# The second sequence's opening rows normalised in full, the opening transposed tile by tile, filler matmuls dropped, and all queues in a new order

## The chip, the cores and the metric

One Trainium2 chip, eight cores, one launch of the same program on each. Every core computes two sequences of 256 tokens by 128 channels with no traffic between cores. The time is the device time of the slowest core in microseconds (us).

## The reference, cut to what matters

```python
def pattention(x, K, V):                       # token-parameter attention, N = 128 or 512 keys
    a = softmax(EMB ** -0.5 * einsum('btc,nc->btn', x, K))
    return einsum('btn,nc->btc', a, V)

x  = layernorm(x_in)
h  = layer_norm(x)
q, k, v = pattention(h, qK, qV), pattention(h, kK, kV), pattention(h, vK, vV)
o  = causal_sdpa(q, k, v)                      # 16 heads of 8 channels, 256 tokens
x  = pattention(o, pK, pV) + x                 # "proj"
x  = pattention(layer_norm(x), fK, fV) + x     # "mix", 512 keys
x1 = x_in + layernorm(x)
Wq = clip(round(W / (mean(abs(W)) + eps)), -1, 1)
out = x1 + layernorm(relu(layernorm(x1) @ Wq1.T + b1) @ Wq2.T + b2)
```

## The kernel before, in words

The two sequences of a core are called A and B, each of two tiles (t = 0 and 1) of 128 tokens. Everything is float32 on 128 partitions. PSUM has eight banks, four named a to d for each sequence in the opening, and from the attention on one pool of eight that a written list (USES) hands out.

Each engine runs a list of pieces written out by hand in the program (in_order, one list for each of SyncE, GpSimd, ScalarE, VectorE, TensorE); an engine takes its pieces strictly in that order, and a piece that waits holds up all that stand behind it on that engine.

- **Opening.** VectorE takes mean and variance of the rows (qkv_stats, L633 and L636), subtracts the mean (qkv_ln, L769) and leaves the division by the deviation to later: the rows are transposed (qkv_ln_T, L840), copied out by ScalarE (qkv_lnT), multiplied with 384 keys (qkv_logits, L881), and the deviation comes in as the scale and in the bias of the exponential (qkv_bias L654, qkv_exp L509). GpSimd computes the inverse deviation (qkv_rstd, L408 and L412) and clears a tile for v (clear_v, L401). Then the probabilities are normalised (qk_prob, L666), transposed, and multiplied with V (k, q, v: L895, L900, L914). k and q are split into a high part (ScalarE) and a low part (VectorE, L679 and L684), and three transfers for each sequence lay them out as strips (stack_high on ScalarE's queue, L483; stack_low on SyncE's, L322).
- **Attention.** Row pass: scores for four heads at a time in a bank (row, L963), after a matmul that lays the causal mask (row_mask_first, L952); VectorE takes the negated maximum of each bank (attn_max, L700, 12 for each sequence). The maxima are transposed (max_T, L971), copied by ScalarE and moved into the strips by a small transfer (move_max, L338). Column pass: scores again, transposed (col_mask_first L980, col L992), ScalarE exponentials (attn_exp, L539), and the product with v (pv, L1013).
- **Tail**, tile by tile: proj, mix, and the feed-forward block (z_T, up L1095, down L1104 and L1109), with layer norms on VectorE whose inverse deviations come from GpSimd. The feed-forward weights are quantised on GpSimd (quantize, 10.6 us of it in all), once a threshold is known: ScalarE sums the magnitudes (weight_sums), TensorE adds over partitions (L871), VectorE makes the threshold (weight_threshold, L622 and L625).
- **Matmuls without a use** keep TensorE occupied: ten at the start (warm, L847), eight in the opening (fill_opening, L851), and six pairs in banks of the pool (fill0, fill4, fill7, fill6, fill3, fill2: L857). A float32 matmul shows as two records in the profile.

Of the kernel before, what the change touches and what calls it, by code (L numbers as in the profile page):

```python
# [8 lines left out]
ALU = mybir.AluOpType  # L9
# [3 lines left out]
P = 128  # L13
# [32 lines left out]
def build_block(nc, x, KT, V, pfKT, pfV, W, b, out):  # L46
# [10 lines left out]
    NS, _, NT, C = x.shape  # L57
# [15 lines left out]
    with ExitStack() as ctx:  # L73
# [60 lines left out]
        def sequence(n):  # L134
# [88 lines left out]
            s.act_ln = track("act_ln", ["lnT"])  # L223
# [33 lines left out]
                (A, "fill0", (1,)), (A, "fill4", (0,)), (A, "row0", (3, 1, 2, 0)), (A, "row1", (5, 6, 4, 7)),  # L257
                (A, "keys", (3,)), (A, "fill7", (1,)), (A, "max_T0", (2,)), (A, "row2", (1, 0, 3, 5)),
                (A, "fill6", (2,)), (A, "col0", (6, 2, 4, 7)), (B, "row0", (1, 0, 6, 3)), (A, "max_T1", (2,)),
                (B, "row1", (5, 4, 7, 2)), (A, "out0", (1,)), (A, "col1", (0, 6, 1, 3)), (A, "att_T:0", (5,)),  # L260
                (A, "col2", (4, 0, 6, 7)), (B, "row2", (1, 2, 3, 5)), (A, "out1", (4,)), (B, "max_T0", (0,)),
                (A, "o_T:0", (6,)), (B, "col0", (1, 7, 2, 0)), (A, "logits:0", (6,)), (B, "max_T1", (3,)),
                (A, "prob_T:0", (5,)), (A, "att_T:1", (6,)), (A, "fill3", (3,)), (A, "out:0", (4,)), (A, "sums", (5,)),
                (A, "o_T:1", (1,)), (B, "col1", (3, 7, 6, 2)), (B, "out0", (0,)), (B, "col2", (4, 5, 1, 3)),
                (A, "logits:1", (7,)), (A, "ln_T:0", (6,)), (B, "att_T:0", (2,)), (A, "prob_T:1", (0,)),
                (A, "mix_logits:0", (6,)), (B, "o_T:0", (7,)), (A, "out:1", (4,)), (B, "out1", (2,)),
                (A, "ln_T:1", (5,)), (B, "logits:0", (0,)), (B, "att_T:1", (1,)), (A, "mix_logits:1", (3,)),
                (B, "o_T:1", (4,)), (B, "prob_T:0", (6,)), (A, "mix_prob_T0:0", (7,)), (A, "mix_prob_T1:0", (2,)),
                (B, "logits:1", (5,)), (B, "out:0", (0,)), (A, "mix_out:0", (1,)), (B, "prob_T:1", (4,)),
                (B, "ln_T:0", (6,)), (B, "out:1", (7,)), (B, "mix_logits:0", (2,)), (A, "mix_prob_T0:1", (5,)),  # L270
                (A, "mix_prob_T1:1", (0,)), (B, "ln_T:1", (4,)), (A, "mix_out:1", (3,)), (B, "mix_logits:1", (6,)),
                (B, "mix_prob_T0:0", (1,)), (B, "mix_prob_T1:0", (7,)), (B, "mix_out:0", (5,)), (A, "z_T:0", (0,)),
                (B, "mix_prob_T0:1", (4,)), (B, "mix_prob_T1:1", (2,)), (A, "up01:0", (3,)), (A, "up23:0", (1,)),
                (B, "mix_out:1", (7,)), (A, "z_T:1", (6,)), (A, "down:0", (0,)), (A, "up01:1", (4,)),
                (A, "up23:1", (5,)), (B, "z_T:0", (2,)), (A, "down:1", (3,)), (B, "up01:0", (6,)), (B, "z_T:1", (1,)),
                (B, "up23:0", (7,)), (B, "up01:1", (4,)), (B, "up23:1", (5,)), (B, "down:0", (2,)), (B, "down:1", (1,)),
                (A, "fill2", (0,))]
# [20 lines left out]
        WARM = 10  # L298
# [5 lines left out]
        def _(sp):  # L304
# [36 lines left out]
            def store(s, t):  # L341
# [19 lines left out]
        def _(pool):  # L361
# [92 lines left out]
            def ffn_rstd(s, t):  # L454
# [16 lines left out]
        def _(act):  # L471
# [30 lines left out]
            def qkv_lnT(s):  # L502
                act.wait_ge(*s.pe_qkv.at("ln_T"))
                copy(s.hT[:], s.a[:, 0:T], scale=SCALE).then_inc(*s.act_ln.done("lnT"))

            def qkv_exp(s, t, name):
                act.wait_ge(*s.dve_bias.at(f"bias{t}"))
                i, done = "qkv".index(name), (s.act_q, s.act_k, s.act_v)["qkv".index(name)].done
                nc.scalar.activation(s.q_exp[:, t, i, :], (s.b, s.c)[t][:, i * NP:(i + 1) * NP], ACT.Exp,  # L509
                                     bias=s.q_bias[:, t, i:i + 1], scale=s.q_rstd[:, 1, t:t + 1],  # L510
                                     accum_out=s.q_sum[:, t, i:i + 1])\
                    .then_inc(*done(f"exp{t}"))
# [65 lines left out]
            def ffn_relu(s, t, a):  # L578
# [8 lines left out]
                (load_x, B), (clear_strips, B), (qkv_lnT, A), (qkv_lnT, B), (qkv_exp, A, 0, 'q'), (qkv_exp, A, 0, 'k'),  # L587
                (qkv_exp, A, 1, 'q'), (qkv_exp, A, 1, 'k'), (qkv_exp, A, 0, 'v'), (qkv_exp, A, 1, 'v'),
                (qkv_exp, B, 0, 'q'), (k_prob_T, A), (q_prob_T, A), (qkv_exp, B, 0, 'k'), (k_high, A), (q_high, A),
                (qkv_exp, B, 1, 'q'), (qkv_exp, B, 1, 'k'), (qkv_exp, B, 0, 'v'), (qkv_exp, B, 1, 'v'), (stack_high, A),  # L590
                (k_prob_T, B), (q_prob_T, B), (k_high, B), (q_high, B), (stack_high, B), (centre_keys,), (max_T, A, 0),
                (attn_exp, A, 0), (max_T, A, 1), (weight_sums,), (attn_out, A, 0), (attn_exp, A, 1), (attn_exp, A, 2),
                (max_T, B, 0), (proj_o_T, A, 0), (proj_exp, A, 0), (max_T, B, 1), (attn_out, A, 1), (attn_exp, B, 0),
                (proj_o_T, A, 1), (attn_exp, B, 1), (attn_out, B, 0), (mix_lnT, A, 0), (proj_exp, A, 1),
                (attn_exp, B, 2), (mix_exp, A, 0), (proj_o_T, B, 0), (attn_out, B, 1), (mix_lnT, A, 1),
# [582 lines left out]
```

## Time and profile before

| | |
|---|---|
| median of the three timed runs | 73.44 us (73.34 to 73.97) |
| the profiled execution's own time | 73.42 us |
| its span, slowest core (core 3) | 71.6 us |
| spans of the eight cores | 70.0 to 71.6 us |
| busy on core 3 | PE 65.2, DVE 51.1, ACT 43.7, POOL 30.1 us |

PE is TensorE's matmul stream, PEld its weight loads, DVE is VectorE, ACT ScalarE, POOL GpSimd, SP SyncE; a q after a name means the engine's instruction queue. The span runs from the first to the last instruction of a core, and 1.8 us of the profiled time lie around it. Busy counts include time in which a matmul is only on its way through the pipeline.

### The profile page before, as it was taken

The numbers are of one execution on the slowest core, as the hardware profiler recorded it, in microseconds if no ns is written. First come the engines' busy times: TensorE is split into PE (matmuls) and PEld (weight loads), VectorE is DVE, ScalarE is ACT, GpSimd is POOL, SyncE is SP. The second block draws the span as 40 slices with busy tenths as digits, with TensorE's granted clock in tenths as the row PEclk, the third lists the DMA queues.
The fourth block names the chain that finished last, engine by engine and source line by source line (L and its number), as shares of the span: only waits on it lengthen the run. The fifth ranks groups of instructions, "written<-read, shape, count | busy, mean of one in ns | idle before, by whom it ended". The sixth has DMA issues, their size and how long they took to land.

```text
span 71.6 us, 1899 instructions; the slowest of 8 cores (70.0 to 71.6 us)
## 1 busy us (share of the span) xinstructions
PE 65.2 (91%) x668; PEld 49.7 (69%) x668; DVE 51.1 (71%) x165; ACT 43.7 (61%) x126; POOL 30.1 (42%) x56
## 2 busy tenths in 40 slices
PE   4999996999999999989999999999889899999910
PEld 4999575867655546737678865958647689899900
DVE  4890499693799997993945516847999998764660
ACT  3942299995304089498639999765745785539100
POOL 5879799100000000000000599999994263343230
PEclk9999999999999999999999999999999999999999
DMA  0979920029066000000000000000000000001021
GB/s 4 249 152 258 293 93 14 0 88 344 21 226 212 10 0 0 14 0 0 0 14 5 0 5 0 9 0 0 0 0 0 0 9 0 0 0 35 6 71 39
DMA packets 3481, 3.89 MB, mean 54 GB/s; under 512 B 464, under 2 KB 2832, under 8 KB 3472
## 3 DMA queue, kind: packets, MB, share of 16 engines
q1 hardware_dynamic: 2784, 3.12, 14.4%
q10 hardware_dynamic: 688, 0.66, 2.8%
q8 instruction: 5, 0.08, 0.4%
q14 instruction: 4, 0.03, 0.2%
HBM read 1.90 MB, written 0.26 MB: 30 GB/s over the span
## 4 chain that ended last, share of the span: by engine, by line
PE 71%; DVE 18%; issue 3%; ACT 2%; POOLq 1%; POOL 1%; DVEq 0%
DVE a_nmax L700 8%; PE bank_d L847 6%; PE bank_a L1013 4%; PE bank_c L1061 4%; PE bank_b L840 3%; PE bank_a L840 3%; PE bank_d L1077 3%; PE bank_c L1013 3%; PE bank_c L840 2%; PE bank_d L851 2%; PE bank_b L963 2%; PE bank_a L980 2%; PE bank_b L1095 2%; DVE q_nmax L647 2%; PE bank_a L895 2%
## 5 line engine op out<-in xcount | busy, mean ns | idle before, releaser
L441 POOL TENSOR_TENSOR p_rstd<-p_mv,power 128x1 f32<-128x1 f32 x4 | 2.2, 562 | 27.4 <-DVE p_mv L739 27.4
L700 DVE TENSOR_REDUCE a_nmax<-bank_b 128x2 f32<-128x512 f32 (+1 forms) x8 | 5.5, 686 | 1.7 <-PE bank_d L963 1.7
L539 ACT ACTIVATE probs<-bank_c 128x512 f32<-128x512 f32 x7 | 4.0, 601 | 2.8 <-PE bank_d L992 2.8
L847 PE MATMUL bank_d<-ones 128*128 128x128 f32 x20 | 4.6, 429 | 1.0 <-DVE ones L613 1.0
L847 PEld LDWEIGHTS bank_d<-ones 128*128 128x128 f32 x20 | 4.3, 331 | 1.0 <-DVE ones L613 1.0
L539 ACT ACTIVATE probs<-bank_a 128x512 f32<-128x512 f32 x6 | 3.5, 600 | 1.1 <-PE bank_b L992 0.8
L539 ACT ACTIVATE probs<-bank_d 128x512 f32<-128x512 f32 x7 | 4.1, 607 | 0.0
L700 DVE TENSOR_REDUCE a_nmax<-bank_d 128x2 f32<-128x512 f32 (+1 forms) x6 | 4.1, 683 | 0.0
L992 PE MATMUL bank_d<-strips 32*128 32x128 f32 x28 | 4.1, 286 | 0.0
L451 POOL TENSOR_TENSOR z_rstd<-z_mv,power 128x1 f32<-128x1 f32 x4 | 2.2, 542 | 4.5 <-DVE z_mv L788 4.5
L431 POOL TENSOR_SCALAR W_neg<-W_sb,W_nthr 128x512 f32<-128x512 f32 x2 | 4.0, 2009 | 0.0
L433 POOL TENSOR_SCALAR W_pos<-W_sb,W_thr 128x512 f32<-128x512 f32 x2 | 4.0, 1999 | 0.0
L456 POOL TENSOR_TENSOR u_rstd<-u_mv,power 128x1 f32<-128x1 f32 x4 | 2.1, 544 | 3.7 <-DVE u_mv L798 3.7
L992 PE MATMUL bank_c<-strips 32*128 32x128 f32 x28 | 3.7, 287 | 0.0
L992 PE MATMUL bank_a<-strips 32*128 32x128 f32 x24 | 3.5, 285 | 0.0
L700 DVE TENSOR_REDUCE a_nmax<-bank_a 128x2 f32<-128x512 f32 (+1 forms) x5 | 3.4, 683 | 0.0
L700 DVE TENSOR_REDUCE a_nmax<-bank_c 128x2 f32<-128x512 f32 (+1 forms) x5 | 3.4, 682 | 0.0
L963 PE MATMUL bank_b<-strips 32*128 32x256 f32 (+1 forms) x20 | 3.3, 310 | 0.0
L963 PE MATMUL bank_d<-strips 32*128 32x128 f32 (+1 forms) x16 | 3.3, 306 | 0.0
L992 PEld LDWEIGHTS bank_d<-strips 32*128 32x128 f32 x28 | 3.2, 184 | 0.1
L1013 PE MATMUL bank_a<-probs,v_head 128*32 128x128 f32 x96 | 3.2, 276 | 0.0
L992 PEld LDWEIGHTS bank_a<-strips 32*128 32x128 f32 x24 | 2.7, 184 | 0.6 <-issue 0.5
(283 smaller groups left out, 230.3 us busy)
## 6 DMA issues: line engine op xcount, KB each, us to landing
strips<-kq_parts SPq DMA_DIRECT2D x4, 256.0 KB, 3.3
W_sb<-in_W SPq DMA_DIRECT2D x1, 512.0 KB, 6.7
strips<-kq_parts ACTq DMA_DIRECT2D x2, 256.0 KB, 2.5
pfV_sb<-in_pfV SPq DMA_DIRECT2D x1, 320.0 KB, 6.4
pfKT_sb<-in_pfKT SPq DMA_DIRECT2D x1, 256.0 KB, 5.6
out<-x_out SPq DMA_DIRECT2D x4, 64.0 KB, 1.6
KT_sb<-in_KT SPq DMA_DIRECT2D x1, 192.0 KB, 3.4
V_sb<-in_V SPq DMA_DIRECT2D x1, 192.0 KB, 6.0
```

The source lines that it names most:

```text
L431: nc.gpsimd.tensor_scalar(W_neg[:, i, :], W_sb[:, i, :], W_nthr[:, i:i + 1], 1.0, ALU.is_lt, ALU.mult)\
L433: nc.gpsimd.tensor_scalar(W_pos[:, i, :], W_sb[:, i, :], W_thr[:, i:i + 1], 1.0, ALU.is_gt, ALU.mult)\
L441: nc.gpsimd.tensor_tensor(s.p_rstd[:, t:t + 1], s.p_mv[:, t, 1:2], power[:, 0:1], ALU.pow)\
L451: nc.gpsimd.tensor_tensor(s.z_rstd[:, t:t + 1], s.z_mv[:, t, 1:2], power[:, 0:1], ALU.pow)\
L539: nc.scalar.activation(dst, bank_of(s, f"col{u}", g)[:].rearrange("p (a b) -> p a b", a=G), ACT.Exp)\
L700: nc.vector.tensor_reduce(s.a_nmax[:, t, g, js[0]:js[-1] + 1], bank_of(s, f"row{u}", g)[:].rearrange("p (a b) -> p a b", a=len(js)), axis= ...
L840: last = nc.tensor.transpose(bank_[:, i * P:(i + 1) * P], src, ident[:])
L847: mm(A.d[:, 0:P], ones[:], ones[:], start=True, stop=True)
L963: last = mm(bank_of(s, f"row{u}", g)[:, n * keys:(n + 1) * keys], strip[:, 1, t * P:(t + 1) * P], strip[:, 0, 0:keys], start=False, stop=j ...
L992: last = mm(bank_of(s, f"col{u}", g)[:, j * P:(j + 1) * P], strip[:, 0, keys * P:(keys + 1) * P], strip[:, 1, t * P:(t + 1) * P], start=j ...
L1013: last = mm(bank_of(s, f"out{t}")[32 * g:32 * g + 32, half * P:(half + 1) * P], v_rows[:, keys, at:at + 32], probs, start=(j, keys) == (0, ...
L1061: mm(tail_bank(s, t, "mix_logits")[:], s.fT[:, tile(t)], fKT_centred[:], start=True, stop=True)\
```

## The change

Named parts:

- **B's opening rows are normalised in full.** VectorE subtracts the mean and multiplies with the inverse deviation in one instruction, so it waits for GpSimd there; B's exponentials take scale 1 and the negated maximum itself as bias. (The bias instruction of B stays in the list, unused by them.) A is as before. keep_x1 of B starts from x_in.
- **Opening transposed tile by tile.** Each tile has its own transpose, into the bank that its logits will use, its own copy (128 columns) and its own semaphore step.
- **No fillers in the pool's banks**, WARM 8 in place of 10, four opening fillers in place of eight.
- **New orders** on all five engines and new banks; among them: B's statistics ahead of A's; on SyncE the 512 KB weights third and the biases last; stack_high of B behind max_T of A and centre_keys on ScalarE; v ahead of k and q for B; weight_sums and the threshold in the attention in place of the tail, and quantize with them; max_T of B's second tile ahead of A's last pv; the tail's transposes and matmuls rearranged.

```diff
-            s.pe_qkv = track("pe_qkv", ["ln_T", "logits0", "logits1"])
+            s.pe_qkv = track("pe_qkv", ["ln_T0", "ln_T1", "logits0", "logits1"])
...
-            s.act_ln = track("act_ln", ["lnT"])
+            s.act_ln = track("act_ln", ["lnT0", "lnT1"])
...
-        WARM = 10
+        WARM = 8
...
             def keep_x1(s, t):
-                pool.wait_ge(*s.dve_ln.at(f"ln{t}"))
                 pool.wait_ge(*s.pool_x1.at("rstd"))
-                nc.gpsimd.tensor_scalar(s.x1[:, t, :], s.h_ln[:, t, :], s.q_rstd[:, 0, t:t + 1], 1.0, ALU.mult, ALU.mult).then_inc(*s.pool_x1.done(f"x1_{t}"))
+                if s is B:
+                    nc.gpsimd.tensor_scalar(s.x1[:, t, :], s.x_in[:, t, :], s.q_mv[:, t, 0:1], s.q_rstd[:, 0, t:t + 1],
+                                            ALU.subtract, ALU.mult).then_inc(*s.pool_x1.done(f"x1_{t}"))
...
-                (qkv_rstd, A), (clear_v, A), (qkv_rstd, B), (x1_rstd, A), (x1_rstd, B), (clear_v, B), (keep_x1, B, 0),
-                (keep_x1, B, 1), (make_centring,), (keep_x1, A, 0), (proj_rstd, A, 0), (keep_x1, A, 1), (quantize, 0),
...
+                (qkv_rstd, B), (qkv_rstd, A), (x1_rstd, A), (clear_v, A), (x1_rstd, B), (make_centring,),
+                (keep_x1, A, 0), (keep_x1, A, 1), (clear_v, B), (quantize, 0), (quantize, 1), (keep_x1, B, 0),
...
-            def qkv_lnT(s):
-                act.wait_ge(*s.pe_qkv.at("ln_T"))
-                copy(s.hT[:], s.a[:, 0:T], scale=SCALE).then_inc(*s.act_ln.done("lnT"))
+            def qkv_lnT(s, t):
+                act.wait_ge(*s.pe_qkv.at(f"ln_T{t}"))
+                copy(s.hT[:, t * P:(t + 1) * P], (s.b, s.c)[t][:, 0:P], scale=SCALE)\
+                    .then_inc(*s.act_ln.done(f"lnT{t}"))
...
-                act.wait_ge(*s.dve_bias.at(f"bias{t}"))
+                if s is B:
+                    act.wait_ge(*s.dve_nmax.at(f"max{t}"))
+                    bias, scale = s.q_nmax, 1.0
+                else:
+                    act.wait_ge(*s.dve_bias.at(f"bias{t}"))
+                    bias, scale = s.q_bias, s.q_rstd[:, 1, t:t + 1]
...
-                (load_x, B), (clear_strips, B), (qkv_lnT, A), (qkv_lnT, B), (qkv_exp, A, 0, 'q'), (qkv_exp, A, 0, 'k'),
...
+                (load_x, B), (clear_strips, B), (qkv_lnT, A, 0), (qkv_lnT, A, 1), (qkv_lnT, B, 0), (qkv_exp, A, 0, 'q'),
+                (qkv_exp, A, 0, 'k'), (qkv_lnT, B, 1), (qkv_exp, A, 1, 'q'), (qkv_exp, A, 1, 'k'), (qkv_exp, B, 0, 'q'),
...
+                (max_T, A, 0), (centre_keys,), (stack_high, B), (weight_sums,), (attn_exp, A, 0), (max_T, A, 1),
...
                 dve.wait_ge(*pool_prep.at("eps1"))
+                if s is B:
+                    dve.wait_ge(*s.pool_ln.at("rstd"))
                 for t in range(NT):
                     dve.wait_ge(*s.dve_ln.at(f"mv{t}"))
-                    centre(s.h_ln[:, t, :], s.x_in[:, t, :], s.q_mv, t).then_inc(*s.dve_ln.done(f"ln{t}"))
+                    if s is B:
+                        normalise(s.h_ln[:, t, :], s.x_in[:, t, :], s.q_mv, s.q_rstd[:, 1, :], t)\
+                            .then_inc(*s.dve_ln.done(f"ln{t}"))
...
-                (make_ones,), (clear_strips, A), (qkv_stats, A), (qkv_ln, A), (qkv_stats, B), (qkv_ln, B),
...
+                (make_ones,), (clear_strips, A), (qkv_stats, B), (qkv_stats, A), (qkv_ln, A), (qkv_ln, B),
...
+                (v_rsum, A), (v_prob_T, A), (qk_rsum, B, 0), (qkv_max, B, 1), (k_low, A), (q_low, A), (v_out, A),
...
+                (attn_max, A, 2), (attn_max, B, 0), (weight_threshold,), (attn_max, B, 1), (proj_o, A, 0),
...
-            def qkv_ln_T(s):
+            def qkv_ln_T(s, t):
                 pe.wait_ge(*pool_prep.at("ident"))
-                pe.wait_ge(*s.dve_ln.at("ln1"))
-                transposes(s.a, [s.h_ln[:, t, :] for t in range(NT)]).then_inc(*s.pe_qkv.done("ln_T"))
+                pe.wait_ge(*s.dve_ln.at(f"ln{t}"))
+                nc.tensor.transpose((s.b, s.c)[t][:, 0:P], s.h_ln[:, t, :], ident[:])\
+                    .then_inc(*s.pe_qkv.done(f"ln_T{t}"))
...
-                (warm,), (qkv_ln_T, A), (fill_opening, A), (fill_opening, A), (fill_opening, A), (qkv_logits, A, 0),
-                (qkv_ln_T, B), (qkv_logits, A, 1), (qkv_logits, B, 0), (qkv_logits, B, 1), (fill_opening, A),
...
+                (warm,), (qkv_ln_T, A, 0), (qkv_ln_T, A, 1), (fill_opening, A),
+                (qkv_logits, A, 0), (qkv_logits, A, 1), (qkv_ln_T, B, 0), (fill_opening, A), (qkv_ln_T, B, 1),
+                (qkv_logits, B, 0), (qkv_logits, B, 1), (fill_opening, A), (fill_opening, A), (k_prob_T, A),
+                (q_prob_T, A), (v_prob_T, A), (k, A), (q, A), (v, A), (row_mask_first, A, 0), (v_prob_T, B),
+                (k_prob_T, B), (q_prob_T, B), (v, B), (k, B), (q, B), (row, A, 0), (row_mask_first, A, 1), (row, A, 1),
...
+                (max_T, B, 1), (pv, A, 2), (col, B, 0), (proj_prob_T, A, 0), (att_T, A, 1), (proj_out, A, 0),
...
+                (mix_logits, B, 1), (mix_prob_T, B, 0, 0), (mix_prob_T, B, 0, 1), (z_T, A, 0), (mix_out, B, 0),
+                (up, A, 0, 0), (mix_prob_T, B, 1, 0), (mix_prob_T, B, 1, 1), (up, A, 0, 1), (z_T, A, 1),
+                (mix_out, B, 1), (up, A, 1, 0), (down, A, 0), (up, A, 1, 1), (z_T, B, 0), (down, A, 1), (up, B, 0, 0),
+                (up, B, 0, 1), (z_T, B, 1), (down, B, 0), (up, B, 1, 0), (up, B, 1, 1), (down, B, 1)])
```

## Rows read from the trace of the kernel before

**Rows 1.** Spans of two of the eight cores and their mean granted TensorE clock.
```profile
core 3: 71.6 us, clock 1.000
core 4: 70.0 us, clock 0.992
```
**Rows 2.** Core 3, one stage: length, busy PE PEld DVE ACT POOL, granted clock.
```profile
37.00:44.50 7.50, 7.50 (x115) 5.56 (x107) 3.18 (x14) 6.97 (x18) 4.25 (x4) 1.00 0.01 2
```
**Rows 3.** Core 3, chain that ended last: start, length, engine, tile, line.
```profile
1.04 4.64 PE bank_d L847 x20
...
6.11 1.20 PE bank_d L851 x6
...
14.29 0.45 PE bank_b L857 x4
...
27.29 3.68 DVE a_nmax L700 x6
...
38.44 0.45 PE bank_d L857 x4
...
39.11 0.12 PE bank_b L871 x2
```
**Rows 4.** Core 4, timeline: warm-up, third bias of the opening, first attention maximum.
```profile
1.04 3.93 PE L847 MATMUL bank_d<-ones 128*128 128x128 f32 x20 [1.04 <-DVE ones L613]
...
9.01 0.23 DVE L654 TENSOR_SCALAR q_bias<-q_nmax,q_rstd 128x3 f32<-128x3 f32 x1
...
17.91 0.68 DVE L700 TENSOR_REDUCE a_nmax<-bank_d 128x4 f32<-128x512 f32 x1
```
**Rows 5.** Core 3, VectorE in the opening, timeline.
```profile
3.21 0.49 DVE L633 BATCH_NORM_STATS2 q_stats<-x_in 128x6 f32<-128x128 f32 x2
...
3.89 0.48 DVE L769 TENSOR_SCALAR h_ln<-x_in,q_mv 128x128 f32<-128x128 f32 x2
...
10.32 0.94 DVE L654 TENSOR_SCALAR q_bias<-q_nmax,q_rstd 128x3 f32<-128x3 f32 x1
...
13.86 0.42 DVE L679 TENSOR_TENSOR kq_parts<-bank_a,kq_parts 128x256 fp32r<-128x256 f32 x1 [0.57 <-ACT kq_parts L473]
...
19.46 0.68 DVE L700 TENSOR_REDUCE a_nmax<-bank_d 128x4 f32<-128x512 f32 x1
```
**Rows 6.** Core 3, ScalarE and GpSimd in the opening, timeline.
```profile
8.92 0.46 ACT L509 ACTIVATE q_exp<-bank_b,q_bias,q_rstd 128x128 f32<-128x128 f32 x1 [0.33 <-DVE q_bias L654]
...
10.29 0.95 POOL L401 MEMSET v_head<- 128x1024 f32 x1
```
**Rows 7.** Core 3, timeline: TensorE awaits strips; B's stack_high; A's first maxima sent.
```profile
18.50 0.18 PEld L963 LDWEIGHTS bank_d<-strips 32*128 32x128 f32 x1 [0.33 <-DMA strips<-kq_parts]
...
19.09 0.60 ACTq L483 DMA_DIRECT2D strips<-kq_parts  x1
...
22.60 0.64 SPq L338 DMA_DIRECT2D strips<-nmaxT  x1
```
**Rows 8.** Core 3, transfers: queue, issues, KB each, us from issue to landing.
```profile
strips<-kq_parts SPq DMA_DIRECT2D x4, 256.0 KB, 3.3
strips<-kq_parts ACTq DMA_DIRECT2D x2, 256.0 KB, 2.5
```
**Rows 9.** Core 3, middle, timeline: last maximum, threshold, B's last attention exponential.
```profile
35.57 0.68 DVE L700 TENSOR_REDUCE a_nmax<-bank_b 128x2 f32<-128x512 f32 x1
...
40.09 0.12 DVE L622 TENSOR_SCALAR W_thr<-bank_b 128x2 f32<-128x2 f32 x1
...
40.24 0.17 DVE L625 TENSOR_SCALAR W_nthr<-W_thr 128x2 f32<-128x2 f32 x1
...
44.66 0.62 ACT L539 ACTIVATE probs<-bank_d 128x512 f32<-128x512 f32 x1
```
**Rows 10.** Core 3, tail, timeline: A's second normalised tile, the last matmuls.
```profile
58.74 0.34 DVE L628 TENSOR_SCALAR z_ln<-x,z_mv,z_rstd 128x128 f32<-128x128 f32 x1
...
66.84 1.06 PE L1109 MATMUL bank_b<-W_q,hidden 128*128 128x128 f32 x8
```

More of the change, by code:

```diff
@@ L256, in build_block @@
         USES = [
[L257 to L276, printed above, removed]
@@ L277, in build_block @@
-                (A, "fill2", (0,))]
+                (A, "row0", (1, 0, 3, 2)), (A, "row1", (5, 6, 4, 7)), (A, "keys", (1,)), (A, "max_T0", (0,)),
+                (A, "row2", (3, 2, 5, 0)), (A, "col0", (1, 6, 4, 7)), (B, "row0", (3, 2, 1, 5)), (A, "max_T1", (6,)),
+                (A, "out0", (0,)), (B, "row1", (4, 7, 6, 3)), (A, "sums", (2,)), (A, "col1", (0, 1, 5, 2)),
+                (A, "att_T:0", (4,)), (A, "col2", (0, 7, 1, 6)), (B, "row2", (5, 3, 2, 4)), (A, "out1", (0,)),
+                (B, "max_T0", (7,)), (A, "o_T:0", (1,)), (B, "col0", (5, 6, 3, 7)), (A, "logits:0", (1,)),
@@ new lines, in build_block @@
+                (B, "max_T1", (2,)), (A, "prob_T:0", (4,)), (A, "att_T:1", (1,)), (A, "out:0", (2,)),
+                (B, "col1", (0, 4, 5, 6)), (A, "o_T:1", (1,)), (A, "ln_T:0", (3,)), (B, "out0", (2,)),
+                (A, "logits:1", (7,)), (B, "col2", (1, 0, 4, 5)), (A, "prob_T:1", (6,)), (B, "att_T:0", (7,)),
+                (A, "mix_logits:0", (2,)), (A, "out:1", (3,)), (B, "o_T:0", (6,)), (B, "out1", (1,)),
+                (A, "ln_T:1", (0,)), (B, "logits:0", (7,)), (B, "att_T:1", (4,)), (A, "mix_logits:1", (5,)),
@@ new lines, in build_block @@
+                (B, "o_T:1", (6,)), (B, "prob_T:0", (3,)), (A, "mix_prob_T0:0", (2,)), (A, "mix_prob_T1:0", (1,)),
+                (B, "logits:1", (0,)), (B, "out:0", (7,)), (A, "mix_out:0", (4,)), (B, "prob_T:1", (6,)),
+                (B, "ln_T:0", (3,)), (B, "out:1", (2,)), (B, "mix_logits:0", (1,)), (A, "mix_prob_T0:1", (0,)),
+                (B, "ln_T:1", (7,)), (A, "mix_prob_T1:1", (6,)), (A, "mix_out:1", (3,)), (B, "mix_logits:1", (4,)),
+                (B, "mix_prob_T0:0", (5,)), (B, "mix_prob_T1:0", (2,)), (A, "z_T:0", (0,)), (B, "mix_out:0", (6,)),
@@ L586, in _ @@
             in_order([
-                (load_x, B), (clear_strips, B), (qkv_lnT, A), (qkv_lnT, B), (qkv_exp, A, 0, 'q'), (qkv_exp, A, 0, 'k'),
[L588 to L595, printed above, removed]
-                (proj_exp, B, 0), (proj_o_T, B, 1), (mix_prob_T, A, 0, 0), (mix_prob_T, A, 0, 1), (proj_exp, B, 1),
@@ new lines, in _ @@
+                (k_prob_T, B), (q_prob_T, B), (v, B), (k, B), (q, B), (row, A, 0), (row_mask_first, A, 1), (row, A, 1),
+                (centre_keys,), (max_T, A, 0), (row_mask_first, A, 2), (row, A, 2), (col_mask_first, A, 0), (col, A, 0),
+                (row_mask_first, B, 0), (row, B, 0), (max_T, A, 1), (pv, A, 0), (row_mask_first, B, 1), (weight_sums,),
+                (row, B, 1), (col, A, 1), (att_T, A, 0), (col_mask_first, A, 2), (col, A, 2), (row_mask_first, B, 2),
+                (row, B, 2), (pv, A, 1), (max_T, B, 0), (o_T, A, 0), (col_mask_first, B, 0), (proj_logits, A, 0),
```

108 lines of the change are left out of this document (54 added, 54 removed).

## The prediction, as it was written before the result was known

> **What bounds the kernel now.** I read the spans first: core 3 is the slowest with 71.6 us, core 4 needs only 70.0 [rows 1], and the slowest core is the metric, so the sums go by core 3. Its profiled time is 73.42 us, that is 1.8 us around the span, and stands at the median of the runs (73.44). Then the chain that ended last, in order of time [rows 3]. It has three regimes. Up to 19.46, where VectorE begins its first attention maximum [rows 5], it goes from engine to engine. From there to about 31 it is VectorE's train of maxima, 24 at 0.6 us from start to start, of which the chain names six in a row [rows 3]; the train's last one ends at 36.25 [rows 9]. From about 31 to 67.9 [rows 10] the chain is mostly TensorE's. The reader should not take that as a proof that TensorE alone bounds there: between 37.0 and 44.5 ScalarE is busy for 6.97 of 7.50 us as well [rows 2], so two engines are full.
>
> Core 4 is an experiment that the trace makes for us. It starts the first attention maximum at 17.91 against 19.46 [rows 4, 5], 1.55 earlier, and its span is 1.6 shorter [rows 1]. What the opening gains comes out at the end whole. What makes core 4 early is TensorE's rate: its 20 warm-up records take 3.93 us [rows 4], core 3's take 4.64, that is 232 ns each [rows 3], while a filler of the same shape takes 0.45 for four later, 112 ns [rows 3]. So the first are at the 1.2 GHz level and the later at 2.4, though the granted clock reads 1.000 for the whole of core 3 [rows 1]. On both cores TensorE has run without a gap since 1.04 when the rate rises, on core 4 inside the warm-up, on core 3 only inside the six filler records that start at 6.11 [rows 3], which is about 7.0.
>
> **The change part by part**, all on core 3, by hand, from its durations.
>
> *Opening, to the first exponential.* Two warm-up matmuls less are four records at 232 ns: TensorE is free at 4.75, not 5.68. But B's statistics now come first. A's statistics began at 3.21 and its centring 0.68 later, 0.24 a tile [rows 5]; I take B's rows to land 0.2 after A's. So A's first centred tile is there at 3.4 + 0.68 + 0.68 + 0.25 = 5.0, and TensorE stands idle for about 0.3 us. Transposes from 5.1, each 0.21 at the low level, one filler of 0.43, A's first logits from 6.0, out at 7.2 as the rate rises on the way. The second logits end at 7.85, then B's first transpose. ScalarE's list puts the copy of that transpose ahead of A's first exponential, so this one starts at about 8.45 against 8.92 [rows 6]: 0.47 earlier, not the full 0.93 of the two warm-ups. B's normalisation on VectorE waits for GpSimd until about 6.05, ahead of A's first maximum at 7.2; it ends at 6.6 and costs nothing. Without the 0.6 of cover it would hold A's maximum one for one.
>
> *Opening, from there to the first attention maximum.* ScalarE is full to the last opening exponential; one exponential takes 0.46 [rows 6]. B's second copy (0.28) now stands in that stream, so its end is only 0.2 to 0.35 earlier. B's three-column bias, 0.23 each [rows 4], leaves the path of B's exponentials, but there VectorE was ahead anyway: nothing. The new VectorE list puts the maximum of B's second tile (0.55) ahead of A's low part of k, which starts at about 13.8 as it did at 13.86 [rows 5]; so A's strips, for which TensorE waited 0.33 us [rows 7], land only 0.1 earlier, and the first rows run at 18.4 in place of 18.50. B's part ends with q, its high part, its low part: by the order v, k, q I get 19.0 to 19.1 for the end of the last low part. First maximum at 19.1 against 19.46 [rows 5]: **-0.4**. Bounds: -0.8 (the whole 0.93 less 0.1) and +0.1 (no gain and a late transfer). I take the value near the strips' row, since a transfer bounds it.
>
> *Transfers.* B's stack_high, issued at 19.09, now stands on ScalarE's queue behind max_T of A, so it is issued at about the time of A's first maxima, 22.60 [rows 7], less the shift. B's strips are wanted ahead of B's maxima, which begin at 27.29 [rows 3]; 22.4 plus 2.5 to landing [rows 8] leaves some 2 us of cover. But 256 KB now travel together with the 8 KB for which the column pass waits. The strip transfers that were issued together land after 2.5 on one queue and 3.3 on the other [rows 8], so the small one can lose up to about 0.9; nothing in the trace shows a small one against a large one, and its slack is some tenths. I take **+0.15**, bounds 0 and +0.9. SyncE's loads move too (weights third, biases last): all of them land before about 11 with no one waiting, so 0.
>
> *Middle.* The threshold's two instructions take 0.32 from 40.09 to 40.41 [rows 9], hidden there; now they stand inside the train of maxima, which is on the chain [rows 3]: +0.3 on VectorE, of which about 0.15 reaches TensorE's masks. And max_T of B's second tile, now ahead of A's last pv (1.0 us), waits for the last maximum of the train, 36.25 [rows 9]. Together B's first column pass starts 0.35 later in its frame, and with it ScalarE's twelve exponentials. Against that TensorE sheds the filler at 38.44 (0.45) and weight_sums (0.12) [rows 3]. ScalarE is full there [rows 2], so what TensorE sheds only takes the slack between B's last exponential, which ends at 45.28 [rows 9], and the end of pv. Sum **+0.15**, bounds +0.35 (nothing taken back) and -0.57 (TensorE alone bounds). I take the value near ScalarE's row. The fillers at 14.29 (0.45) [rows 3] and right behind it stand on the chain, but the transposes behind them began when VectorE gave B's probabilities: 0. quantize moves from 41 to about 29, and 10.6 us of it end near 40, ahead of the first proj_rstd; its result is used 3 us later.
>
> *Tail.* A's first z transpose goes ahead of B's first mix product and fills a gap of TensorE, up of A goes between the transposes, and B's first down covers the copy for B's last up. By hand TensorE then waits about 0.5 for A's second normalised tile (58.74 to 59.08 before [rows 10]), which now stands ahead of B's last mix product, and ends its last matmul at 67.4 to 67.6 in place of 67.9 [rows 10]. **-0.35**, bounds -0.7 (no such wait) and +0.2.
>
> Sum: -0.4 + 0.15 + 0.15 - 0.35 = -0.45, so 73.42 - 0.45 = **73.0 us**.
>
> *A rule to weigh against it.* Core 3's third bias, 128x3, took 0.94 us while GpSimd cleared v for 0.95 from 10.29 [rows 5, 6]; the same instruction on core 4, ahead of that clearing, took 0.23 [rows 4]. The Trainium skill, page "SBUF — State Buffer", section "Who interferes with whom", says why: VectorE and GpSimd share a port pair that is an exclusive lock, a tensor_scalar in a two-port mode takes it, and whoever comes second is blocked for the whole instruction. By that rule, the trace agrees. In the change the clearing for A falls at about 8.2 to 9.1, on A's second bias, which ScalarE wants only at 9.6, and the clearing for B at 11.5, just behind A's last probabilities at 11.3. I take 0.
>
> **The rivals.** *TensorE alone bounds the middle:* its share of the chain speaks for it, ScalarE's 6.97 of 7.50 [rows 2] against it. Then the middle gives -0.57 in place of +0.15: 73.0 - 0.72 = 72.3. *The rise of the clock slips (slower):* on the late cores TensorE now idles 0.3 us, more where x lands late, between warm-up and transposes, ahead of the rise. Nothing shows what such a gap does. If on one of the eight cores the low level lasts past the second logits, at 7.3, both logits and a transpose cost some 1.2 us more until the first exponential: 73.0 + 1.2 = 74.2, slower than before. *The small transfer loses the full 0.9* instead of 0.15: 73.75; the B strips' row bears it, the different queues speak against it. *The lock meets the probabilities:* as the third bias, 0.94 - 0.23 = +0.7: 73.7, if A's probabilities run 0.2 later than I reckon. That lock is the one of the page named above.
>
> **How the numbers follow.** Forecast 0.45, TensorE bound 0.29, clock 0.14, transfer 0.07, lock 0.05. One run of this kernel cannot tell 1% (0.7 us) from no change. Below 72.7 lie most of the TensorE case (0.25) and the lower edge of the forecast (0.09): faster 0.34. Above 74.2 lie half of the clock case, some of the two others, and the forecast's upper edge, for stalls in orders this long that I cannot see: slower 0.18. Same 0.48. The range takes in the TensorE case with a better tail (72.3 - 0.35 = 71.95) and the clock case: 71.9 to 74.3.
>
> **What would show it.** On the slowest core: first exponential near 8.45, first attention maximum near 19.1, a gap of the train in front of B's maxima no longer than the 0.6 of before, B's first column pass about 0.35 late against the train, ScalarE full from there to B's last exponential, and the last matmul 0.35 earlier against the end of pv. It is wrong if warm-up matmuls at 232 ns go on past 7.3, if the maxima's transfer delays the first column pass, if clearing stretches an instruction on the path, or if TensorE and not ScalarE is full in the middle.

## The result and the profile after

The changed kernel takes 74.66 us (median of four runs, 74.45 to 74.72) beside 73.41 for the kernel before on the same chip: a ratio of 1.0152, with an interval of 1.0105 to 1.0199. It is slower by 1.5%; 73.0 had been forecast, and the range ended at 74.3.

The spans show at once that this is not one slower kernel but two groups of cores. All eight cores of the changed kernel:

```profile
core 0: 70.9 us, clock 0.997
core 1: 70.8 us, clock 0.991
core 2: 70.9 us, clock 0.994
core 3: 70.8 us, clock 0.991
core 4: 70.9 us, clock 0.986
core 5: 72.8 us, clock 0.992
core 6: 72.9 us, clock 0.986
core 7: 72.8 us, clock 0.990
```

Five cores beat the slowest core before (71.6 [rows 1]) by 0.7 to 0.8; three are 1.2 to 1.3 worse, and the slowest is the metric. In each of the four runs two or three cores lie at 72.7 to 72.9, the others at 70.7 to 71.0, with nothing between; in the four runs they were cores 5, 6, 7, then 2, 3, 5, then 1, 2, 5, then 1 and 7. Which cores are late changes from run to run, but in each run some are. Nor does the mean granted clock sort them.

Where the two groups part is read from the opening. First an early core: core 0, timeline (start, length, engine, line, operation, result<-sources, records, idle before and what ended it).

```profile
1.04 3.78 PE L861 MATMUL bank_d<-ones 128*128 128x128 f32 x16 [1.04 <-DVE ones L622]
...
5.44 0.37 PE L890 MATMUL bank_b<-ident,h_ln 128*128 128x128 f32 x1 [0.62 <-DVE h_ln L784]
...
6.27 0.88 PE L896 MATMUL bank_b<-KT_sb,hT 128*128 128x384 f32 x2
...
7.86 0.23 DVE L669 TENSOR_SCALAR q_bias<-q_nmax,q_rstd 128x3 f32<-128x3 f32 x1
...
8.12 0.46 ACT L518 ACTIVATE q_exp<-bank_b,q_bias,q_rstd 128x128 f32<-128x128 f32 x1
...
18.17 0.68 DVE L715 TENSOR_REDUCE a_nmax<-bank_b 128x4 f32<-128x512 f32 x1
...
21.10 0.60 ACTq L486 DMA_DIRECT2D strips<-kq_parts  x1
21.30 6.11 SPq L336 DMA_DIRECT2D strips<-nmaxT  x2
23.74 0.32 PE L1007 MATMUL bank_b<-strips 32*128 32x128 f32 x1 [0.27 <-DMA strips<-nmaxT]
...
26.32 0.69 DVE L715 TENSOR_REDUCE a_nmax<-bank_d 128x4 f32<-128x512 f32 x1 [0.90 <-PE bank_b L978]
```

Here the first exponential starts at 8.12 (8.92 before [rows 6]) and the first attention maximum at 18.17 (19.46 before [rows 5]). Now core 6, the slowest, in the same view, and the stretch from 3 to 10 of the stage table (length, busy PE, PEld, DVE, ACT, POOL, then the granted clock):

```profile
1.04 3.78 PE L861 MATMUL bank_d<-ones 128*128 128x128 f32 x16 [1.04 <-DVE ones L622]
...
5.66 0.45 PE L890 MATMUL bank_b<-ident,h_ln 128*128 128x128 f32 x1 [0.84 <-DVE h_ln L784]
...
6.57 1.62 PE L896 MATMUL bank_b<-KT_sb,hT 128*128 128x384 f32 x2
...
7.98 1.48 PE L896 MATMUL bank_c<-KT_sb,hT 128*128 128x384 f32 x2
...
10.05 0.88 PE L896 MATMUL bank_b<-KT_sb,hT 128*128 128x384 f32 x2
...
11.20 0.95 POOL L399 MEMSET v_head<- 128x1024 f32 x1
11.45 0.85 DVE L681 TENSOR_SCALAR q_prob<-q_exp,q_rsum 128x128 f32<-128x128 f32 x2
...
20.11 0.68 DVE L715 TENSOR_REDUCE a_nmax<-bank_b 128x4 f32<-128x512 f32 x1
```

```profile
3.00:10.00 7.00, 6.08 (x21) 4.15 (x20) 3.78 (x16) 2.33 (x6) 5.98 (x13) 1.00 0.82 215
```

The same pair of logits takes 1.62 and 1.48 on core 6 and 0.88 later and on core 0: 1.2 against 2.4 GHz. TensorE had idled for 0.84 ahead of the transposes, and does not run at the upper level until about 9.4. Core 7 is alike (idle 0.90, upper level from about 9.8). The granted clock of the stretch reads 1.00 all the same, as it did before, so the level has to be read from lengths.

Core 5 is late for another reason:

```profile
5.17 0.45 PE L890 MATMUL bank_b<-ident,h_ln 128*128 128x128 f32 x1 [0.35 <-DVE h_ln L784]
...
6.08 1.24 PE L896 MATMUL bank_b<-KT_sb,hT 128*128 128x384 f32 x2
...
8.02 1.01 DVE L669 TENSOR_SCALAR q_bias<-q_nmax,q_rstd 128x3 f32<-128x3 f32 x1
...
8.06 0.95 POOL L399 MEMSET v_head<- 128x1024 f32 x1
...
10.70 1.52 DVE L681 TENSOR_SCALAR q_prob<-q_exp,q_rsum 128x128 f32<-128x128 f32 x2
11.19 0.95 POOL L399 MEMSET v_head<- 128x1024 f32 x1
...
20.04 0.69 DVE L715 TENSOR_REDUCE a_nmax<-bank_b 128x4 f32<-128x512 f32 x1
```

Its clock rises inside the first logits (1.24 in place of 0.88; the second take 0.81), so its first bias is due 0.16 after core 0's, though its transposes began 0.27 ahead. That is enough: GpSimd begins to clear A's value tile at 8.06, and a product of 128x3 numbers takes 1.01 in place of 0.23, up to the end of the clearing. What is late by that then meets B's clearing (11.19 to 12.14), and two quotients take 1.52 instead of 0.47. On cores 6 and 7 the second clearing catches the quotients as well. All three come out together, with the first maximum at 20.04 to 20.11: the clearings act as gates, and a core passes at one opening or at the next.

From the first maximum on both groups run alike. In stages, from landmarks of VectorE's timeline, core 0 and core 6 against core 3 before: to the first maximum -1.29 and +0.65; from there to B's first row maximum 8.15 and 8.17 against 7.82, +0.33 and +0.35; on to A's first proj_y 12.30 and 12.29 against 11.98, +0.3; from there to the end 32.3 on all three, 0. The sums are -0.7 and +1.3, which are the differences of the spans (70.9 and 72.9 against 71.6).

### The profile page after: what moved, and what is told of

It reads as the page before. It is cut to its first block, busy times and chain, and to the rows that moved or that the text cites. A ratio compares the mean times of both kernels' runs of the same rounds, so it can differ in the third digit from the quotient of the medians.

```text
span 72.9 us, 1827 instructions; the slowest of 8 cores (70.8 to 72.9 us)
## 1 busy us (share of the span) xinstructions
PE 63.5 (87%) x632; PEld 45.3 (62%) x632; DVE 51.5 (71%) x163; ACT 43.0 (59%) x128; POOL 31.1 (43%) x56
## 4 chain that ended last, share of the span: by engine, by line
PE 53%; DVE 23%; DMA 8%; issue 6%; ACT 5%; POOLq 1%; POOL 1%; DVEq 0%
DVE a_nmax L715 11%; DMA x_in<-in_x 4%; PE bank_a L854 3%; DMA strips<-nmaxT 3%; PE bank_b L1028 3%; PE bank_c L1124 3%; PE bank_b L1007 2%; PE bank_b L1076 2%; PE bank_b L854 2%; PE bank_b L896 2%; PE bank_b L1110 2%; PE bank_c L896 2%; ACT q_exp L518 2%; PE bank_c L854 2%; PE bank_a L1124 2%
## 5 line engine op out<-in xcount | busy, mean ns | idle before, releaser
L548 ACT ACTIVATE probs<-bank_b 128x512 f32<-128x512 f32 x8 | 4.7, 604 | 1.5 <-PE bank_d L1007 1.5
L861 PE MATMUL bank_d<-ones 128*128 128x128 f32 x16 | 3.8, 431 | 1.0 <-DVE ones L622 1.0
L715 DVE TENSOR_REDUCE a_nmax<-bank_b 128x4 f32<-128x512 f32 (+1 forms) x6 | 4.0, 682 | 1.0 <-PE bank_a L978 1.0
L1007 PE MATMUL bank_b<-strips 32*128 32x128 f32 x32 | 4.2, 284 | 0.3 <-DMA strips<-nmaxT 0.3
L861 PEld LDWEIGHTS bank_d<-ones 128*128 128x128 f32 x16 | 3.5, 330 | 1.0 <-DVE ones L622 1.0
L1007 PEld LDWEIGHTS bank_b<-strips 32*128 32x128 f32 x32 | 3.3, 185 | 1.3 <-issue 0.6
L715 DVE TENSOR_REDUCE a_nmax<-bank_c 128x2 f32<-128x512 f32 (+1 forms) x6 | 4.1, 680 | 0.0
L591 ACT ACTIVATE hidden<-bank_b,b_sb 128x128 f32<-128x128 f32 x8 | 2.5, 368 | 2.0 <-PE bank_b L1110 2.0
L978 PE MATMUL bank_c<-strips 32*128 32x128 f32 (+1 forms) x16 | 3.3, 306 | 0.0
L978 PE MATMUL bank_d<-strips 32*128 32x256 f32 (+1 forms) x18 | 3.3, 308 | 0.0
```

The lines of the kernel that those rows point to most:

```text
L548: nc.scalar.activation(dst, bank_of(s, f"col{u}", g)[:].rearrange("p (a b) -> p a b", a=G), ACT.Exp)\
L591: nc.scalar.activation(s.hidden[:, a, tile(t)], half[:, a % 2 * P:(a % 2 + 1) * P], ACT.Relu, bias=b1_sb[:, a:a + 1]).then_inc(*s.act_tail ...
L715: nc.vector.tensor_reduce(s.a_nmax[:, t, g, js[0]:js[-1] + 1], bank_of(s, f"row{u}", g)[:].rearrange("p (a b) -> p a b", a=len(js)), axis= ...
L861: mm(A.d[:, 0:P], ones[:], ones[:], start=True, stop=True)
L978: last = mm(bank_of(s, f"row{u}", g)[:, n * keys:(n + 1) * keys], strip[:, 1, t * P:(t + 1) * P], strip[:, 0, 0:keys], start=False, stop=j ...
L1007: last = mm(bank_of(s, f"col{u}", g)[:, j * P:(j + 1) * P], strip[:, 0, keys * P:(keys + 1) * P], strip[:, 1, t * P:(t + 1) * P], start=j ...
```

## The experiments

Two causes were to be told apart: an idle TensorE whose clock then rises late, and clearings that turn any delay into a step of 1.9 us. The first four runs are a square of the two edits (with and without longer warm-up, with and without GpSimd's clearings), and one that removes the idle stretch in another way. To take the clearings away, ScalarE writes the same zeros in its own idle stretches.

**Ten warm-up products.**

```
-        WARM = 8
+        WARM = 10
```

> The changed kernel with ten warm-up products in place of eight. Theory of the two causes (TensorE's idle stretch ahead of A's transposes lets the rise of its clock come late on some cores; GpSimd's two clearings of the value tiles hold VectorE's small products up and make one late step of 1.9 us out of any delay): no core idles over 0.3 us ahead of the first transpose, every core is at the upper level by 7.2, no first exponential later than 9.2 (the end of the first clearing), but the second clearing still catches the late cores, whose spans stay at 72.3 to 72.8: 74.0 to 74.6. Rival, the clock alone: first exponential by 8.9, first row maximum by 19.0, no core above 71.7: 73.3 to 73.5. Rival, the clearings alone: as the changed kernel, 74.5 to 74.8.

Measured: 75.7 us, 1.0326 of before (1.0305 to 1.0347); four of the five runs (75.57 to 75.82) are slower than with eight, the profiled one (74.65) is not. In it no first exponential came behind 9.16, and no core ran A's second logits at the low level; still five of the eight cores had spans of 72.6 to 72.9. Cores 1 and 6 idled all the same, for 0.75 and 0.34, but their first transposes took 0.30, at the upper level, and their clock did not slip. Two cores side by side, the early core 7 (70.9) and the late core 5 (72.6); the clock is at the upper level on both:

```profile
6.17 0.88 PE L896 MATMUL bank_b<-KT_sb,hT 128*128 128x384 f32 x2
...
7.76 0.23 DVE L669 TENSOR_SCALAR q_bias<-q_nmax,q_rstd 128x3 f32<-128x3 f32 x1
...
18.12 0.69 DVE L715 TENSOR_REDUCE a_nmax<-bank_b 128x4 f32<-128x512 f32 x1
```

```profile
6.38 0.88 PE L896 MATMUL bank_b<-KT_sb,hT 128*128 128x384 f32 x2
...
7.96 1.04 DVE L669 TENSOR_SCALAR q_bias<-q_nmax,q_rstd 128x3 f32<-128x3 f32 x1
...
8.03 0.95 POOL L399 MEMSET v_head<- 128x1024 f32 x1
...
19.96 0.69 DVE L715 TENSOR_REDUCE a_nmax<-bank_b 128x4 f32<-128x512 f32 x1
```

A bias that begins 0.20 later ends 1.01 later, and the first maximum comes 1.84 later, though neither core had a slow clock. That is the gate by itself, and it rules out the clock alone. I had the size too low: in the other runs of this kernel some cores lay at 73.8 to 74.0, a third group that no profiled run shows. Their mean granted clock reads 0.977, on all other cores of this kernel 0.986 to 1.000, but no trace shows whether that is its cause; it stays open.

**ScalarE writes the zeros** (eight warm-up products).

```
-                nc.gpsimd.memset(s.v_head[:], 0.0).then_inc(*pool_prep.done(f"v_zero{s.n}"))
...
+            def zero_v(s):
+                act.wait_ge(*dve_prep.at("ones"))
+                copy(s.v_head[:].rearrange("p t h r -> p (t h r)"), ones[:, 0:1].broadcast_to([P, NT * H * 32]), scale=0.0)\
+                    .then_inc(*act_zero.done(f"v_zero{s.n}"))
...
-                (clear_strips, B), (qkv_lnT, A, 0), (qkv_lnT, A, 1), (qkv_lnT, B, 0),
+                (clear_strips, B), (zero_v, A), (qkv_lnT, A, 0), (qkv_lnT, A, 1), (zero_v, B), (qkv_lnT, B, 0),
```

> The changed kernel with ScalarE writing the zeros of the value tiles (A's behind its strips, B's behind A's two copies, both in idle stretches of it), GpSimd only their columns of ones. Theory of the two causes: small products of VectorE take 0.23 to 0.3 us on every core; cores that rise early end at 70.6 to 70.9, those like core 5 no longer stand out (71.0), those that idle over 0.8 us at the low level still have their first exponential at 9.8, lose only the 0.4 to 0.5 us of the second clearing and end at 72.2 to 72.5: 73.9 to 74.3. Rival, the clock alone: 74.5 to 74.8. Rival, the clearings alone: no core above 71.2, 72.8 to 73.1.

Measured: 74.32 us, 1.0135 (1.0107 to 1.0163). In the profiled run (74.17) seven cores lie at 70.6 to 71.1 and one, core 0, at 72.4; in the three others two to four cores are late (72.3 to 72.9). Core 0:

```profile
5.31 0.45 PE L894 MATMUL bank_b<-ident,h_ln 128*128 128x128 f32 x1 [0.49 <-DVE h_ln L788]
...
6.22 1.62 PE L900 MATMUL bank_b<-KT_sb,hT 128*128 128x384 f32 x2
...
8.54 0.24 DVE L673 TENSOR_SCALAR q_bias<-q_nmax,q_rstd 128x3 f32<-128x3 f32 x1
...
9.54 0.45 ACT L522 ACTIVATE q_exp<-bank_b,q_bias,q_rstd 128x128 f32<-128x128 f32 x1
...
11.39 0.47 DVE L685 TENSOR_SCALAR q_prob<-q_exp,q_rsum 128x128 f32<-128x128 f32 x2
```

This is the slip by itself: biases and quotients take their short times, only the rise is late (about 10), and it costs some 1.5 of span against the other cores. Here 0.49 us of idle time were enough; core 2 of the same run idled 0.44 and rose at about 7. The length of the idle stretch is not all: cores 1 and 4 idled for 0.55 and 0.59, ran their first transpose in 0.30, at the upper level already, and were early. One part of the expectation missed: on some early cores a pair of quotients took up to 0.87, beside GpSimd's product for the kept residual (0.73 from 9.63 on core 4).

**Both edits.**

> Both edits: ten warm-up products, and the zeros of the value tiles written by ScalarE. Theory of the two causes: every core at the upper level by 7.2, first exponential between 8.2 and 8.8, first row maximum between 18.1 and 18.7, all spans between 70.8 and 71.5: 72.8 to 73.3. Rival, the late transfers and the middle: spans of 72 and more stay, over 74. Rival, either cause alone: as the run with that edit only.

Measured: 72.98 us, 0.9946 (0.9931 to 0.9961). In the profiled run all spans lie between 70.6 and 71.1, all first exponentials between 7.83 and 8.28. The two causes together are the whole loss, and each alone leaves late cores. A sum of two costs would not do that: without the clearings the longer warm-up gains 1.3 (74.32 to 72.98), beside them it gains nothing even in the run without the third group (74.65 against 74.66), and in the median it costs 1.0, a part of which is the third group's and unexplained.

**A's statistics first, zeros by ScalarE, eight warm-up products.**

```
-                (qkv_stats, B), (qkv_stats, A), (qkv_ln, A), (qkv_ln, B),
+                (qkv_stats, A), (qkv_ln, A), (qkv_stats, B), (qkv_ln, B),
```

> The changed kernel with A's statistics and centring first on VectorE, as in the kernel before, eight warm-up products, and the zeros of the value tiles written by ScalarE. Theory of the two causes: A's first centred tile is there by 4.6, so the transposes follow the warm-up at once (no idle over 0.1 us); every core at the upper level by 7.2, first exponential between 7.6 and 8.5, all spans between 70.3 and 71.3: 72.3 to 73.1. Rival, that eight warm-up products are too few whatever follows them: some cores still rise after 9, spans of 72.2 and more, 74 and more.

Measured: 73.05 us, 0.9962 (0.9947 to 0.9976), no span above 71.5. So eight products are enough if something follows them: all cores but one idle for 0.28 or less, and the latest to rise (core 1, first logits 1.03) does so at about 6.2. Core 3 idles for 0.57, as its rows land late, but has risen by its first transpose (0.30). The first exponentials came at 8.15 to 8.75, later than expected; A's root stands behind B's on GpSimd.

**The kernel before with zeros by ScalarE.**

> The kernel before with ScalarE writing the zeros of the value tiles in its idle stretches, GpSimd only their columns of ones; all else as it was. Theory: the stretched products of VectorE (0.9 to 1.1 us for 0.28 on most cores) go; cores whose first exponential comes by 8.1 gain up to 0.7 (spans 70.3 to 70.7), the core whose clock rises last (first exponential at 8.9) only 0.2 to 0.3, since there the clearing coincided with a smaller part of the work; the slowest core sets the time: 73.0 to 73.3. Rival, the clearing costs every core the same: 72.6 to 72.8. Rival, it costs nothing where the clock is even: 73.4.

Measured: 73.2 us, 0.9966 (0.9947 to 0.9984). As expected, the clearings cost the old kernel little: there the slowest core is the one whose clock rises last (first exponential 8.88 on cores 6 and 7, spans 71.4 and 71.5), while the others gain (70.4 to 71.0).

**Six warm-up products, zeros by ScalarE.**

> The run with zeros by ScalarE alone, with six warm-up products in place of eight. Theory (idle of TensorE ahead of the transposes at the low level lets the rise slip): the warm-up ends by 3.95 and every core idles 1.1 to 1.8 us; every core that has not risen by then does not rise before 8.5; more cores are late than with eight (half of the eight or more), with first exponentials at 9.3 to 10 and spans of 72.2 to 72.9: 74.2 to 74.8. Rival, that the count of warm-up products does not matter and the late cores come of something else: as with eight, one to four late cores at 72.3 to 72.5, 74.2 and less. Rival, that fewer products free the way: 73.0.

Measured: 75.19 us, 1.0269 (1.0235 to 1.0302); the profiled run took 74.35. Idle for 1.12 to 1.56 ahead of the transposes, seven of the eight cores run A's first logits at the low level (1.62) and have spans of 71.8 to 72.6; the eighth, idle for 1.32, had risen by then (first transpose 0.30, span 70.8). More idle time, more late cores: over the four runs 25 of 32 cores end at 71.8 or later, with eight products 10 of 32. The first exponentials came at 8.94 to 9.76, some earlier than expected, since three cores rose inside A's second logits (1.20 to 1.25). Yet other runs have cores at 73.1 to 73.9, and the median lies above what was expected. Their granted clock reads 0.988 to 0.999, not the 0.977 of the third group above; no trace shows one of them, and their cause stays open too.

**Twelve warm-up products, clearings as in the change.**

> The changed kernel with twelve warm-up products, GpSimd's clearings where the change has them. Theory (the clearings make steps out of any delay): no core slips behind 7.2 with its rise, yet the transposes come at 5.7 to 6.7, the first maxima of nearly every core meet the first clearing and the first quotients the second: first exponentials from 9.0 on, six or more cores at 72.6 to 74.0: 74.5 to 75.8, no faster than with ten. Rival, idleness alone made the change slow: 73.3 to 73.6.

Measured: 74.89 us, 1.0192 (1.017 to 1.0214). No core idles ahead of the transposes and none runs logits at the low level, and six of the eight lie at 72.5 to 72.8. Four of the six have their first bias held up (0.32 to 0.99), and all six their first exponential at 9.04 to 9.11 and A's first transposed quotients at 12.4 to 12.7, behind the second clearing. Over the four runs 22 of 32 cores end at 72.5 or later, in the changed kernel 11 of 32. A busier TensorE does not mend the change while the clearings stand.

**B's upper strips early again**, on top of both edits.

```
-                (max_T, A, 0), (centre_keys,), (stack_high, B), (weight_sums,),
+                (stack_high, B), (max_T, A, 0), (centre_keys,), (weight_sums,),
```

> The run with both edits (ten warm-up products, zeros by ScalarE; 72.98), and B's upper strips moved again directly behind B's two copies, ahead of the maxima's transposition, as in the kernel before. Theory (the transfer term, put at 0.15, was 0.33): the first column products no longer wait for the small move of the maxima, the pause of VectorE ahead of B's row maxima shrinks from 0.90 to 0.55 to 0.6: 72.6 to 72.75. Rival, the pause is TensorE's own order: 72.9 to 73.05.

Measured: 72.95 us, 0.9946 (0.9927 to 0.9965), no faster than with both edits alone. Yet the mechanism is there. Core 0, the pause ahead of B's first row maximum (0.90 in the changed kernel, 0.56 before):

```profile
26.25 0.69 DVE L719 TENSOR_REDUCE a_nmax<-bank_d 128x4 f32<-128x512 f32 x1 [0.56 <-PE bank_b L982]
```

From the first maximum to the end it is 52.4 on every core, 52.7 to 52.8 with the strips late: 0.3 less on each. In the profiled runs it is lost in how late the latest core's opening is (first exponential up to 8.59 here, 8.28 in the other): on core 6 through the clock (first logits 1.27), on core 1 through rows that land late (statistics at 4.25, logits 0.88). That the other runs lose it in the same way is not shown. A gain on each core was shown, one in the time was not.

**The old middle and tail behind the new opening** (both edits; orders and banks of the kernel before from the row products on, with its remaining fillers).

> The opening of the changed kernel with both edits, but from the row products on the orders and banks of the kernel before on all engines (its fillers there too, B's upper strips early, the threshold late, the transposed maxima of B behind A's second product, the old tail); B's kept residual ahead of the quantisation. Theory (the middle and the tail of the change cost 0.25 to 0.3 where minus 0.2 was expected, beside the transfers): 72.3 to 72.5. Rival, the change's middle and tail are worth what was expected of them (0.2 to 0.35 less time): 72.8 to 73.0. Rival, only the transfers differ: 72.6 to 72.75, as the run with the strips moved early.

Measured: 72.8 us, 0.9918 (0.9895 to 0.9941), where 72.3 to 72.5 was expected: missed. From the first maximum to A's first proj_y it takes 19.8 on all cores, as before; with the new middle and early strips it was 20.1. To the end it is 52.3 against 52.4, so behind this opening the new tail gives back 0.2 of the 0.3 that the new middle costs. That is inside what the median can tell apart.

**Two tries with A first**, on the old middle, with A's root first on GpSimd and its mask and residual work behind the opening; eight warm-up products. The second changes three places of the first.

> The run with the old middle, and an opening without either cause: eight warm-up products with A's statistics, centring and root first (B's full normalisation behind A's first maxima), ScalarE's first exponentials ahead of B's copies, and on GpSimd the lower mask and the work for the kept residuals behind the opening's last product of VectorE. Theory: the transposes follow the warm-up within 0.3 us, first exponential between 7.3 and 8.0, first row maximum between 17.4 and 18.0, spans 69.7 to 70.3: 71.5 to 72.1. Rival, the late B becomes the limit (its normalised tiles wait for the root and for A's maxima): first row maximum 18.2 and later, 72.4 to 72.9. Rival, the rise of the clock slips again on some core: a span above 71.5, over 73.

> The run with A first and GpSimd's later work behind the opening, with three places changed: B's full normalisation ahead of A's first maxima on VectorE, the quotients of A's first tile ahead of B's first maxima there, and A's value exponentials ahead of B's first on ScalarE. Theory (in that run B was the limit: ScalarE waited 0.51 at 10.48 for B's maxima between A's exponentials): that wait goes, from the first exponential to A's first transposed quotients 2.6 to 2.8 in place of 3.62, first row maximum 17.6 to 18.4, slowest span 70.5 to 70.7: 72.3 to 72.6. Rival, B's later products only shift the wait to the first strips: 72.9 to 73.3 as there.

Measured: 73.2 us (0.9975, 0.9961 to 0.9989) and 73.3 (0.998, 0.9961 to 0.9998). Both missed. In the first the first exponential did come at 7.6 to 8.4, but B became the limit: the first maximum was at 18.55 and later on all cores. In the second the wait only moved: TensorE stood idle for 1.55 ahead of B's first logits on core 3, for copies that ScalarE holds behind A's exponentials, and from the first exponential to A's first transposed quotients it took 3.23 in place of 2.7.

**GpSimd's later work behind the opening**, with the old middle.

> The run with the old middle, ten warm-up products and zeros by ScalarE, and GpSimd's lower mask and the work for the kept residuals behind the opening's last product of VectorE. Theory (any of GpSimd's elementwise work holds VectorE's small products up): the pairs of quotients take 0.47 in place of 0.6 to 0.87, the first row maximum comes 0.1 to 0.3 earlier: 72.5 to 72.75. Rival, only the long clearings matter: 72.8 as without it.

Measured: 72.87 us, 0.9917 (0.9894 to 0.994). A's first quotients took 0.47 a pair on all eight cores, as expected, yet the time stayed: in the profiled run the slowest core was 6, whose first logits took 1.32, with a first exponential at 8.63. It and the run with the old middle are the fastest versions here, 0.8% below the kernel before.

## Why the prediction was wrong

**The step that failed** is "Opening, to the first exponential", and in it the 0.3 us of idle time, with a rise "on the way". It took B's rows to land 0.2 behind A's 3.21 and A's first centred tile to be there at 5.0. The statistics began at 3.47 on core 5, 3.74 on core 0 and 3.96 on core 6, and the transposes at 4.99 to 5.72; the idle stretches were 0.17 to 0.90. What sorts the cores is whether the clock has risen by the first transpose. Cores 0, 1, 3 and 4, idle for 0.56 to 0.81, run it in 0.30 to 0.37 and are early. Cores 6 and 7, idle for 0.84 and 0.90, still run it in 0.45, at the low level, and rise at 9.4 and later. Cores 2 and 5 run it in 0.42 and 0.45 too, but idled only 0.17 and 0.35, and rise by 7. I had taken one core's row for a quantity that differs between cores and runs, where the maximum over eight counts. The rival "The rise of the clock slips" said what came, with a chance of 0.14. Its price of 1.2 was too low: on core 6 the first exponential is 1.7 later than on core 0 (9.80 against 8.12) and the first maximum 1.94. A smaller slip: two products less shorten the warm-up by 0.86 (4.64 to 3.78), where 0.93 was reckoned.

**The lock at 0** is the second miss. A's clearing was put "on A's second bias" where it does no harm, and B's "just behind A's last probabilities". On the early cores that is what happens (the second bias takes 0.36 to 0.80, and A's quotients for k and q end at 10.9 to 11.0). But the distance was 0.2 us on one side, and the delays at hand were larger; the rival that had the clearing meet the probabilities got 0.05 and a price of 0.7. The two do not add: the clearings alone put the first maximum 1.84 back (cores 5 and 7 with ten products), the slip alone costs some 1.5 of span (zeros by ScalarE), and core 6, with both, is 1.94 behind core 0. Not every instruction is caught. A maximum over logits, a tensor_reduce, that begins inside the clearing takes its usual 0.56 (from 8.12 on core 2 with twelve products, clearing 8.04 to 8.99), and ScalarE's first exponential its usual 0.46 (from 8.12 on core 0 of the changed kernel, clearing 8.03 to 8.98). The Trainium skill, page "SBUF — State Buffer", section "Who interferes with whom", states that on trn2 a tensor_reduce never contends with GpSimd and that ScalarE never waits on anyone; the trace agrees. Nor does ScalarE hold VectorE up: A's centring takes 0.48 for both tiles while ScalarE writes the zeros (from 4.88 on core 0, zeros 4.37 to 5.41), as it does without them.

**From there to the first maximum**: forecast -0.4, bounds -0.8 and +0.1. Early cores gained 1.3, late ones lost 0.65; both lie outside the bounds. The early cores owe part of their gain to a clock that had risen and to biases and quotients that escaped the clearings, as core 4 did before [rows 4]; how much is not separated.

**Transfers**: forecast +0.15 within 0 to +0.9; measured 0.33, by the run with the strips moved back. The mechanism was right, and the size twice the forecast.

**Middle**: forecast +0.15 within -0.57 to +0.35; measured +0.3. B's first column pass comes 0.33 later against the train (10.35 behind its first row maximum, 10.02 before), as reckoned, but nothing was taken back from it: shedding TensorE's fillers seems to have been worth nothing, as ScalarE's row had suggested [rows 2]; no run takes them off alone.

**Tail**: forecast -0.35 within -0.7 to +0.2; measured 0 to -0.06. A's second normalised tile does come 0.5 earlier against proj_y, but B's last one, for which VectorE waits 0.66 for GpSimd's root in both kernels, only 0.13, and the last matmul 0.05.

The forecast sum was -0.45. On the slowest core it is +1.3: 1.05 of the difference is the opening, 0.35 the tail, 0.35 transfers and middle together.

## What to carry to other kernels

Where the slowest of eight cores is the metric, read an opening on all cores before moving a thing in it, and price a wait by its spread, not by one core's row. Do not trade a warm-up that ends in time for one that leaves TensorE idle before its clock has risen: cover the gap, or bring its first real work forward. A long clearing on GpSimd among VectorE's small products is a gate that turned a delay of 0.2 us into one of 1.84 here; let ScalarE write the zeros in an idle stretch.

## What the runs showed of the hardware

- TensorE's rise from 1.2 to 2.4 GHz came at about 3.9 to 7.1 on cores without an idle stretch ahead of it, at a different time on each core and in each run. On cores that idled and still ran their first transpose at the low level (0.42 to 0.45), it came by 7 after 0.17 to 0.44 us of idle time, and at about 8.3 to 10, by the lengths of the products, after 0.49 to 1.56. Others that idled for 0.55 to 1.32 ran that transpose at the upper level (0.30) and were not late, so the length of the stretch alone does not decide.
- VectorE's product of 128x3 numbers took 0.23 us alone and up to 1.04 under a clearing of 128x1024 by GpSimd that lasts 0.95, though it touches other data and can begin before the clearing does (7.96 against 8.03).
- ScalarE needs 1.04 to 1.06 us for the same zeros, about as long as GpSimd.
